# Attention keys tiled at multiples of 128, probability turns in three groups per pair, and the expert weights' upper halves on VectorE

## What was changed

Keys get tiles of their own, at multiples of 128 (128, 128, 128, 128, 37), while queries keep the tiles of 37 and four times 128. A key tile below the diagonal is turned as whole 128 x 128 blocks, and on the diagonal only the 37 x 37 corner (EDGE) is left, which a small matrix product against columns of the identity turns; the rest of these 37 columns is set to zero once. Turns are made in three groups per pair (key tiles 0; 1 and 3; 2 and all corners), and all of a pair's turned probabilities stay in SBUF side by side (head 1 in reversed order) instead of in two alternating buffers. The order of turns, scores and weighings on TensorE changes, the second narrowest score is no longer widened to 256 columns, and the separate turn of the first tile goes. The upper halves of the expert weights move from ScalarE to VectorE, at the end of the pair's work, and their lower halves are written over the raw piece.

```diff
+KSTART = [128 * j for j in range(NT)]
+KSIZE = [min(128, T - 128 * j) for j in range(NT)]
+EDGE = T - KSTART[-1]
+KSPAN = T + EDGE
+KBACK = KSPAN - 128
+TGROUPS = [(0,), (1, 3), (2,)]
...
-NTURN = NT
+NTURN = 3
...
-            shared = sb("shared", [128, 3328])
+            shared = sb("shared", [128, NT * KSPAN + 1024])
             es_hi = sb("es_hi", [128, 2, 512], F32R)
-            es_lo = sb("es_lo", [128, 2, 512], F32R)
...
-            probT = shared[:, 0:2048].rearrange("p (a h n) -> p a h n", a=2, h=2)
-            es_raw = shared[:, 2048:3072].rearrange("p (a n) -> p a n", a=2)
-            probT0 = sb("probT0", [T0, 2, T0])
+            es_raw = shared[:, NT * KSPAN:NT * KSPAN + 1024].rearrange("p (a n) -> p a n", a=2)
+
+            def probT(h, j, lo, hi):
+
+                at = KSPAN * j if h == 0 else T + KBACK * (NT - 1 - j)
+                return shared[0:KSIZE[j], at + lo:at + hi]
+
+            edges = [shared[:, 0:NT * KSPAN].rearrange("p (k n) -> p k n", k=NT)[:, :, 0:EDGE],
+                     shared[:, T:T + NT * KBACK].rearrange("p (k n) -> p k n", k=NT)[:, :, 0:EDGE]]
...
-                        for half, t in enumerate((es_hi, es_lo)):
-                            sp.dma_start(wsplit[half, e, k], t[:, n % 2, :].bitcast(F32)
-                                         ).then_inc(es_out[n % 2], 16)
+                        for half, t in enumerate((es_hi[:, n % 2, :].bitcast(F32), es_raw[:, n % 2, :])):
+                            sp.dma_start(wsplit[half, e, k], t).then_inc(es_out[n % 2], 16)
...
-                            nc.gpsimd.tensor_tensor(es_lo[:, k, :], es_raw[:, k, :], es_hi[:, k, :].bitcast(F32),
+                            nc.gpsimd.tensor_tensor(es_raw[:, k, :].bitcast(F32R), es_raw[:, k, :], es_hi[:, k, :].bitcast(F32),
                                                     ALU.subtract).then_inc(es_lo_done, 1)
...
-                            claim(fr, u, ("xT", next(g for g, tiles in enumerate(TURNS) if i in tiles)))
-                            cols = slice(START[i], START[i] + SIZE[i])
+                            cols = slice(KSTART[i], KSTART[i] + KSIZE[i])
+                            claim(fr, u, ("xT", next(g for g in range(len(TURNS)) if turned_tokens(g)[1] >= cols.stop)))
                             n = slice(half * 512, half * 512 + 512)
                             for c in range(CC):
-                                mm = three(banks[fr.banks[u][0]][0:SIZE[i], :], (xhi[:, c, cols], xlo[:, c, cols]),
+                                mm = three(banks[fr.banks[u][0]][0:KSIZE[i], :], (xhi[:, c, cols], xlo[:, c, cols]),
                                            (whi[:, 2, c, n], wlo[:, 2, c, n]), c == 0, c == CC - 1)
...
-                        parts = [(0, HT), (HT, TP)] if wide else [(0, max(n, 256) if i else n)]
+                        parts = [(0, HT), (HT, TP)] if wide else [(0, n)]
...
-                    def turn_p(b, p, j):
+                    def turn_p(b, p, group):
 
                         at_pair = b * NPAIR + p
                         for h in range(2):
 
-                            pe.wait_ge(turn_done[h], 1 + at_pair * NTURN + j)
...
+                            pe.wait_ge(turn_done[h], 1 + at_pair * NTURN + group)
+                            at = 0
+                            for j in TGROUPS[group]:
+                                for i in reversed(range(j + 1, NT)):
+                                    if j == 0 and i in (NT - 1, 1):
+
+                                        if (min(i, 2), h) == BY_DVE:
+                                            pe.wait_ge(norm_dve_done, at_pair + 1)
+                                        else:
+                                            pe.wait_ge(norm_done, at_pair * len(BY_POOL) + BY_POOL.index((min(i, 2), h)) + 1)
+                                        pe.sem_inc(passed_pe, 1)
+                                    mm = nc.tensor.transpose(
+                                        turned[h][:, at + (i - j - 1) * 128:at + (i - j) * 128],
+                                        prob[:, p % 2, h, P_AT[i] + KSTART[j]:P_AT[i] + KSTART[j] + 128],
+                                        ident[:, :])
+                                at += (NT - 1 - j) * 128
+                            if group == NTURN - 1:
+                                pe.wait_ge(norm_done, (at_pair + 1) * len(BY_POOL))
+                                pe.sem_inc(passed_pe, 1)
+                                for k in range(NT):
+                                    j = NT - 1 - k if h else k
+                                    rows = SIZE[j]
+                                    mm = nc.tensor.matmul(
+                                        turned[h][0:EDGE, at + k * EDGE:at + (k + 1) * EDGE],
+                                        prob[0:rows, p % 2, h, P_AT[j] + KSTART[j]:P_AT[j] + KSTART[j] + EDGE],
+                                        ident[0:rows, rows - EDGE:rows], start=True, stop=True)
                             mm.then_inc(turn_ready[h], 1)
-
...
                     def weigh(b, p, j):
...
-                        at = START[max(j, 1)] - T0
                         for h in range(2):
-                            pe.wait_ge(turn_done[h], 1 + at_pair * NTURN + j + 1)
-                        if j == 0:
+                            pe.wait_ge(turn_done[h], 1 + at_pair * NTURN + (NTURN if j else 1))
+                        if j in (0, NT - 1):
                             pe.sem_inc(passed_pe, 1)
+                        lo = max(KSTART[j], T0)
                         for h in range(2):
                             cols = slice(p * 128 + 64 * h, p * 128 + 64 * h + 64)
-                            mm = nc.tensor.matmul(y_text[64 * h:64 * h + 64, at:512], v[0:SIZE[j], j, cols],
-                                                  probT[0:SIZE[j], j % 2, h, 0:512 - at],
+                            mm = nc.tensor.matmul(y_text[64 * h:64 * h + 64, lo - T0:512], v[0:KSIZE[j], j, cols],
+                                                  probT(h, j, lo - KSTART[j], T - KSTART[j]),
                                                   start=(j == 0), stop=(j == NT - 1))
                         mm.then_inc(pv_done, 1)
...
                     def weigh_first(b, p):
-                        pe.wait_ge(first0_done, b * NPAIR + p + 1)
-                        pe.sem_inc(passed_pe, 1)
                         for h in range(2):
                             cols = slice(p * 128 + 64 * h, p * 128 + 64 * h + 64)
                             mm = nc.tensor.matmul(y_first[64 * h:64 * h + 64, 0:T0], v[0:T0, 0, cols],
-                                                  probT0[:, h, :], start=True, stop=True)
+                                                  probT(h, 0, 0, T0)[0:T0], start=True, stop=True)
                         mm.then_inc(y_ready, 1)
...
                             turn_p(b, p, 1)
-                            turn_first(b, p)
                             weigh(b, p, 0)
-                            for j in range(NT):
-                                if more:
-                                    scores(fr, nxt, NT - 1 - j)
-                                if j + 2 < NT:
-                                    turn_p(b, p, j + 2)
-
-                                if j + 3 < NT:
-                                    weigh(b, p, j + 1)
-                                elif j + 2 > NT - 1:
-                                    weigh(b, p, j)
+                            turn_p(b, p, 2)
+                            if more:
+                                scores(fr, nxt, 4)
+                            weigh(b, p, 1)
+                            weigh(b, p, 2)
+                            if more:
+                                scores(fr, nxt, 3)
+                            weigh(b, p, 3)
+                            if more:
+                                scores(fr, nxt, 2)
+                                scores(fr, nxt, 1)
+                            weigh(b, p, 4)
                             weigh_first(b, p)
+                            if more:
+                                scores(fr, nxt, 0)
...
                         for p in range(NPAIR):
@@ -775,14 +782,10 @@
                             if more:
                                 upper_qk(fr, "K", nxt)
                             take_turned(b, p, 1)
-                            take_first(b, p)
+                            take_turned(b, p, 2)
                             for j in range(NT):
-                                if j + 2 < NT:
-                                    take_turned(b, p, j + 2)
                                 if more:
                                     expo(fr, nxt, NT - 1 - j)
-                            if not last:
-                                split_upper(b, p)
                             if p == NPAIR - 2 and not last:
...
-                    def take_turned(b, p, j):
+                    def take_turned(b, p, group):
 
```

(68 more changed lines are left out.)

## The program it belongs to

```python
h = concat([patch_tokens(x) @ W + b with class token and pos_emb, txt], axis=1)   # (4, 549, 256)
# attention
q, k, v = (einsum('ntc,hdc->nhtd', layernorm(h), w) for w in (w_q, w_k, w_v))
a = softmax(where(causal, -inf, einsum('nhtd,nhsd->nhts', q, k) / 8))
h = h + einsum('nhts,nhsd->nthd', a, v).reshape(n, t, -1) @ w_o
# experts, on x = layernorm(h): top 2 of 8, weights by softmax of the two probabilities
h = h + sum over the chosen e of weight_e * ((silu(x @ gate_e) * (x @ up_e)) @ down_e)
```

## The kernel as it stood

| what | value |
|---|---|
| median of three runs | 949.75 us (948.79 to 950.5) |
| the profiled execution's own time | 950.31 us |
| its span in the trace | 948.6 us |
| mean granted TensorE clock | 0.945 of full speed |
| TensorE matmul busy | 854.0 us (90%) |
| VectorE busy | 540.0 us (57%) |
| ScalarE busy | 432.6 us (46%) |
| GpSimd busy | 384.0 us (40%) |
| TensorE busy from 100 to 600 us | 480.6 of 500 us |
| waits of TensorE from 120 to 600 us, the longest one | 2.0 us |

### Profiler output for the unedited kernel

The page is one execution under the profiler, slowest core; times in us unless marked ns, Lnnn a source line. Parts: engine busy times, 40 slices in busy tenths (PEclk is TensorE's granted clock), DMA queues, the critical chain, the costliest instruction groups (busy, mean ns, idle before and its releaser), DMA issues. The chain is left out here.

```text
span 948.6 us, 19393 instructions
## 1 busy us (share of the span) xinstructions
PE 854.0 (90%) x5952; PEld 652.3 (69%) x5952; DVE 540.0 (57%) x1562; ACT 432.6 (46%) x1188; POOL 384.0 (40%) x460
## 2 busy tenths in 40 slices
PE   4999999989999998999999999998079998999992
PEld 3766666777666686666668767747078887888882
DVE  2776666745666664666767566645643443444441
ACT  2357767505767631777671466751003322223220
POOL 1045646303646420556550233421153444455541
PEclk9999999999999997999999999989558999999997
DMA  9503232311233311232421000001782666543334
GB/s 223 158 2 121 81 134 91 101 61 39 98 125 99 113 57 61 68 123 79 134 82 59 21 2 2 1 1 45 259 288 46 178 178 178 146 88 59 55 47 115
DMA packets 57346, 90.52 MB, mean 95 GB/s; under 512 B 5974, under 2 KB 27080, under 8 KB 57192
## 3 DMA queue, kind: packets, MB, share of 16 engines
q1 hardware_dynamic: 49176, 78.16, 25.1%
q0 software_dynamic: 8064, 11.02, 6.9%
HBM read 53.11 MB, written 37.68 MB: 96 GB/s over the span
## 5 line engine op out<-in xcount | busy, mean ns | idle before, releaser
L406 POOL TENSOR_TENSOR prob<-prob,share 128x549 f32<-128x549 f32 (+4 forms) x288 | 188.1, 676 | 296.2 <-DVE share L910 292.0
L716 ACT ACTIVATE prob<-prob,low 128x549 f32<-128x549 f32 (+4 forms) x320 | 169.2, 530 | 29.0 <-DVE low L904 26.2
L904 DVE CUSTOM_DVE_ANT_0 prob<-work,mask 128x552 f32<-128x552 f32 (+4 forms) x320 | 133.1, 459 | 38.9 <-PE work L544 33.9
L564 PE MATMUL turned<-ident,prob 128*128 128x128 f32 (+1 forms) x896 | 138.1, 285 | 4.3 <-DVE shared L928 2.0
L593 PE MATMUL y_text<-shared,v_mem 37*64 37x512 f32 (+4 forms) x640 | 133.2, 494 | 0.0
L564 PEld LDWEIGHTS turned<-ident,prob 128*128 128x128 f32 (+1 forms) x896 | 99.9, 136 | 34.0 <-issue 22.8
L726 ACT ACTIVATE shared<-turned 37x512 f32<-37x512 f32 (+4 forms) x160 | 74.6, 466 | 91.1 <-PE turned L564 90.0
L1210 POOL DMA_INDIRECT ysum<-yb,row x42 | 66.5, 1583 | 109.3 <-DMA ysum<-yb,row 87.5
L544 PEld LDWEIGHTS work<-qk_hi 64*128 64x128 f32 (+1 forms) x384 | 34.1, 171 | 91.4 <-DVE low L904 43.7
L864 DVE TENSOR_TENSOR qk_lo<-work,qk_hi 128x552 fp32r<-128x552 f32 x64 | 46.9, 732 | 85.3 <-ACT qk_hi L697 85.3
L481 PE MATMUL work<-xhi,weights_a 128*128 128x276 f32 x256 | 81.7, 319 | 11.7 <-issue 6.9
(11 more groups left out here) (190 smaller groups left out, 1809.0 us busy)
## 6 DMA issues: line engine op xcount, KB each, us to landing
ring<-wsplit SPq DMA_DIRECT2D x16, 1536.0 KB, 9.3
wsplit<-es_hi SPq DMA_DIRECT2D x48, 256.0 KB, 2.1
wsplit<-es_lo SPq DMA_DIRECT2D x48, 256.0 KB, 2.4
shared<-_L_ffn_kernel_gating_EDF SPq DMA_DIRECT2D x16, 256.0 KB, 2.8
shared<-in_L_ffn_kernel_up_EDF SPq DMA_DIRECT2D x16, 256.0 KB, 2.9
shared<-in_L_ffn_kernel_down_EFD SPq DMA_DIRECT2D x16, 256.0 KB, 2.9
out<-ysum SPq DMA_DIRECT2D x1, 2196.0 KB, 8.9
acc<-in_txt SPq DMA_DIRECT2D x4, 512.0 KB, 8.8
```

Of the source, the lines that this page charges most:

```text
L406: nc.gpsimd.tensor_tensor(rows, rows, share[0:SIZE[i], p % 2, i, h:h + 1].to_broadcast([SIZE[i], SEEN[i]]), ALU.mult).then_inc(norm_done, 1)
L564: mm = nc.tensor.transpose(turned[h][0:SIZE[j], at:at + 128], prob[:, p % 2, h, P_AT[i] + START[j]:P_AT[i] + START[j] + SIZE[j]], ident[:, :])
L716: nc.scalar.activation(rows, rows, ACT.Exp, scale=-1.0, bias=low[0:SIZE[i], p % 2, i, h:h + 1], accum_out=total[0:SIZE[i], p % 2, i, h:h + ...
L904: nc.vector.tensor_tensor_reduce(dst, src, m, 1.0, 3.0e38, ALU.add, ALU.min, low[rows, p % 2, i, h:h + 1]).then_inc(unit_free, 1)
```

## Expected

The prediction took a chain through widest score, exponentials and normalisation to swallow TensorE's 40 us saving: 3 to 5 us longer over 28 pairs, minus 4 at batch ends, about 951 us, no change; range 928 to 972.

## On the chip

New time over old: 1.087, so slower.

| what | before | after |
|---|---|---|
| median | 949.81 us (4 runs) | 1032.56 us (1029.76 to 1034.84, 4 runs) |
| ratio of the times | | 1.087, 95% interval 1.084 to 1.090 |
| profiled execution's own time, span | 950.31, 948.6 us | 1031.36, 1029.6 us |
| mean granted TensorE clock | 0.945 | 0.890 |
| TensorE matmul busy, 100 to 500 us | 382.0 of 400 us | 348.1 of 400 us |

The kernel is 83 us slower, and the attention is where it happens: the expert part begins 81 us later than before and then runs as before. The page's first lines, of the kernel after, show an idler TensorE whose clock is down by tenths all through the attention (the first two thirds of the line).

The account below looks back on a forecast made before the run.

Parts of the forecast that it names:

- TensorE's work would shrink by 1.3 us per pair: TensorE in the attention: turns save about 0.6 us, weighings 0.7 us per pair, about 40 us over 32 pairs if TensorE stayed the limit.
- The failed term: Third turn group on TensorE: ten small edge products replace two small turns, by estimate 0.07 us each in a longer row.
- A chain of masks, exponentials and normalisation would swallow the saving: Attention: normalisation starts only after the widest score and its exponentials, then needs 4.04, 0.67 and about 0.9 us on GpSimd.
- The loop would be 0.1 to 0.2 us longer per pair: Attention pair: third turn group put ahead of the widest score, first turn ending sooner after it; 3 to 5 us over 28 pairs.
- The stretch from the first turn's end to the widest score's end: Attention pair: third turn group, about 1.2 us, now stands ahead of the widest score, where only about 0.4 us goes.
- The stretch from there to the next first turn's end: After the widest score: VectorE loses its copies there, so the first turn ends about 0.6 us sooner after that score.
- The pair that was read: Attention pair of the profile before that the prediction used, 15.0 us from one first turn to the next (101.12 to 116.11).
- The strongest way to the slower side, VectorE's expert-weight copies: Copies before the next pair's Q and first turned copy delay the second turn group 0.6 us per pair; near 968 us.
- The four batch ends would keep about 1 us each: At the four batch ends TensorE's saving stays, about 1 us each, minus 4 us.

## Afterwards

### Why the prediction was wrong

**Main cause.** The kernel is 83 us slower because TensorE, no longer the limit, waits twice in every pair (0.86 and 1.20 us in a plain one, which is not at a batch's start or end), its granted clock falls to half behind these waits, and the ten edge products that the change adds (1.18 us per pair) lie on the loop of dependences. With the waits filled by turns that nobody reads, and nothing else changed, the kernel took 998.0 us, 34.5 less. With the edge products left out as well it took 965.8 us, 32.3 less again. Of the last 16 us over the kernel before, about 10 lie between the first and the last widest score of the attention: 0.2 us in each of 24 plain pairs, 5 in all, 1.2 us in each of the three pairs ahead of a batch's end (18.3 against 17.1), and small differences at the batches' starts. No run takes them apart further, and the rest stays open.

**TensorE's work would shrink by 1.3 us per pair: half of it failed.** The weighings fell by 0.7 us as estimated, from 133.3 to 111.4 us of busy time over 32 pairs. The turns did not fall by 0.6 us but rose: 146.4 us before, with the small ones, and 154.0 with the edges in the run with the waits filled. The failed term is the edge product, set at 0.07 us; no row showed that figure, the small turns that were read took 0.13. A turn is one instruction, an edge product is two, and five products take 0.59 us, 0.12 each. The groups behind the two sums, before and with the waits filled (the 47.0 us of edges are the same there as in the kernel after):

```profile
L564 PE MATMUL turned<-ident,prob 128*128 128x128 f32 x640 | 101.5, 285 | 2.8 <-DVE shared L928 2.0 <-ACT shared L726 0.2
L564 PE MATMUL turned<-ident,prob 128*37 128x128 f32 x256 | 36.6, 285 | 1.4 <-issue 0.8 <-POOL prob L406 0.3
L577 PE MATMUL y_first<-ident,prob 37*37 37x37 f32 x64 | 8.3, 213 | 0.0
...
L574 PE MATMUL turned<-ident,prob 128*128 128x128 f32 x640 | 107.0, 288 | 4.1 <-issue 1.4 <-POOL prob L417 1.1 <-ACT shared L745 0.2
```

**A chain of masks, exponentials and normalisation would swallow the saving: right.** TensorE was busy 382 of 400 us before and 348 after, and waits for masks 67 us in all, where it had waited next to nothing for them.

**The loop would be 0.1 to 0.2 us longer per pair: wrong, by its sizes.** With the waits filled and the clock held a pair takes 16.03 us, 1.4 us more than a plain pair before. The stretch from the first turn's end to the widest score's end was to grow by 0.8 us (1.2 for the third turn group, less 0.4); it grew by 1.4, from about 4.95 to 6.39 us, as the third group takes 1.92 us. The stretch from there to the next first turn's end was to shrink by 0.6 us, because VectorE loses copies there. It takes 9.65 us, and took 9.67 in plain pairs before, so nothing was gained: in both kernels GpSimd's last normalisation, which the first turns wait for, begins 8.4 us after the last products of the widest score. The pair that was read hid this. It is the longest plain pair of its batch, 15.0 us against 14.6, with 10.04 us in this stretch, so 0.4 us of room that the sum counted on was not there in the others. That the third group stands ahead of the widest score, on which the prediction rested its loss, mattered little: put behind it, with the waits filled, the kernel took 992.6 us against 998.0, and a pair 15.9 us against 16.03.

**The clock was missing from the sum.** The prediction let TensorE wait and priced the waits at nothing beyond themselves. The granted clock goes from 1.00 to 0.50 at about the second wait, and stays there over the projection and the first turns, which had by then become part of the loop: eight turns took 1.9 us instead of 1.46. This cost 1.08 us per pair (17.11 with the waits open, 16.03 with them filled); the one plain pair of the changed kernel whose clock stayed at 1.00, with both waits in it, took 16.04 us. The Trainium skill's page "TensorE: Matmul & The Clock Gate" (Part 1, "What's actually happening") has it that the throttled state is the default and activity releases it. The trace agrees as far as activity goes: idle turns that only made activity held the clock at 1.00 from 100 to 200 us.

**The two losses hide each other.** Leaving out only the edge products gave 13.3 us, not the 38 of 1.2 us in each of 32 pairs, as TensorE's clock then fell earlier and stayed at half about twice as long (6.8 against 3.4 us in the pairs looked at). One of the two had to be held still to price the other.

**The strongest way to the slower side, VectorE's expert-weight copies, was not it.** With these copies back on ScalarE the kernel took 1029.15 us, 3.4 less. That was measured with the clock falling; with the waits filled it was not tried, but the piece of GpSimd's last normalisation that holds the first turns up there, its first, takes 0.46 us as in the kernel before.

**The four batch ends would keep about 1 us each: wrong.** In the pair ahead of a batch's end the widest score comes 20.7 us after its predecessor (17.1 before), and the step into the second batch takes 56.5 us (53.0). Only behind the last widest score of all, where no next pair follows, 2.7 us were gained.

### What to carry to other kernels

Before work is taken from the busiest engine, walk the loop of dependences once with that engine free: what it gains is bounded by the loop, and new small work that lies on the loop is paid in full, however idle the engine is elsewhere; moving it to another place on the same loop gained little here. Read more than one turn of the loop: a slower one shows room that the others don't have. A wait on TensorE costs more than its own length when the granted clock falls behind it, so price it from the clock column of the windows, and test it by filling the gap. When two costs feed each other, take one away and hold it there before the other is measured.

### What the runs showed of the hardware

- Two gaps of 0.86 and 1.20 us, with work between them, were enough for the granted clock to go to 0.50 in 23 of the 24 plain pairs of the changed kernel (mean over such a pair 0.90, in one 0.81); the other had both gaps and kept 1.00 (16.04 us, from 428 us). In the kernel before, where a plain pair has no wait of TensorE above 0.16 us and one pair in each of the first three batches one of 0.40 to 0.45 us, the clock was 1.00 from 60 to 160 us.
- Less work between the same two gaps went with more time at half clock: 6.8 us in a pair without the edge products, 3.4 us with them.
- In these traces a float32 product on TensorE is two instructions where a turn is one, and a product of 37 columns costs 0.12 us, as much as a turn of 128 columns (eight in 0.97 us).
- Narrowing the second narrowest score from 256 to 166 columns changed little: of its products on float32r operands the first took 342 ns in the mean against 383, the others 272 against 275 to 278, and the whole score 0.50 us against 0.55.
